# Symmetric squarings: two of four block rows half multiplied, half transposed

**Trace summary.** How to read it: one execution, slowest core, us unless ns; L and a number is a source line. 1 busy time by engine, 2 the same in 40 slices (tenths; PEclk the granted TensorE clock), 3 DMA queues, 4 the chain that set the end, 5 groups by cost and what they waited for, 6 DMA issues and landing times.

```text
span 339.6 us, 5075 instructions; the slowest of 8 cores (338.7 to 339.9 us)
## 1 busy us (share of the span) xinstructions
PE 315.0 (93%) x1693; PEld 226.8 (67%) x1693; DVE 217.5 (64%) x760; ACT 199.4 (59%) x428; POOL 86.9 (26%) x135
## 2 busy tenths in 40 slices
PE   8999999999889997999997999699998999899992
PEld 8876666666433345785576979677685786677772
DVE  1889876844777768322345364792408898799866
ACT  3558777683388845352644445563326438999860
POOL 0748775631000002000001020020002041076562
PEclk9999999999999999799999999979999999999998
DMA  6999200000000000000000000000000007900001
GB/s 208 310 303 318 96 0 2 0 2 0 0 0 1 1 2 0 0 0 0 2 0 0 2 1 2 0 1 2 0 0 1 2 0 157 208 10 2 3 1 62
DMA packets 4393, 14.43 MB, mean 42 GB/s; under 512 B 656, under 2 KB 1168, under 8 KB 3984
## 3 DMA queue, kind: packets, MB, share of 16 engines
q1 hardware_dynamic: 4368, 14.12, 14.5%
HBM read 10.45 MB, written 0.52 MB: 32 GB/s over the span
## 4 chain that ended last, share of the span: by engine, by line
PE 74%; ACT 12%; DVE 10%; issue 2%; POOL 1%; POOLq 0%; DVEq 0%; ACTq 0%
PE PS L1465 8%; PE PS L459 8%; PE PS L1450 8%; PE PS L1521 8%; PE PS L395 7%; PE PS L397 7%; PE PS L396 7%; ACT SM L766 4%; ACT PT L778 4%; PE PS L1534 4%; PE PS L1396 3%; PE PS L411 2%; PE PS L403 2%; ACT GA L669 1%; DVE ST L332 1%
## 5 line engine op out<-in xcount | busy, mean ns | idle before, releaser
L459 PE MATMUL PS<-powers 128*128 128x512 f32 x176 | 53.6, 435 | 7.3 <-DVE powers L516 4.0
L349 POOL TENSOR_TENSOR AFFINE<-VE,MHALF 128x4 f32<-128x4 f32 (+3 forms) x30 | 29.8, 992 | 111.2 <-DVE NMEAN L341 109.1
L459 PEld LDWEIGHTS PS<-powers 128*128 128x128 f32 x176 | 32.3, 194 | 20.3 <-issue 5.4
L669 ACT ACTIVATE GA<-PS,GB 128x128 f32<-128x128 f32 (+3 forms) x72 | 27.4, 425 | 29.0 <-PE PS L1534 16.7
L395 PE MATMUL PS<-mats,hnL 128*128 128x512 f32 x88 | 41.5, 471 | 0.2 <-DVE hnL L938 0.2
L397 PE MATMUL PS<-mats,hnH 128*128 128x512 f32 x88 | 35.1, 399 | 0.0
L396 PE MATMUL PS<-mats,hnH 128*128 128x512 f32 x88 | 35.0, 398 | 0.0
L375 ACT ACTIVATE hn<-XR,AFFINE 128x128 f32<-128x128 f32 x56 | 23.1, 483 | 14.8 <-POOL AFFINE L362 14.7
L1450 PE MATMUL PS<-aggS,W 128*128 128x512 f32 x64 | 30.0, 593 | 0.0
L1465 PE MATMUL PS<-hr,W 128*128 128x512 f32 x64 | 28.8, 605 | 0.0
L635 ACT ACTIVATE hr<-H,AFF 128x512 f32<-128x512 f32 x32 | 24.2, 805 | 4.4 <-PE PS L1465 4.2
(11 more groups left out here) (257 smaller groups left out, 627.6 us busy)
## 6 DMA issues: line engine op xcount, KB each, us to landing
XR<-in_x SPq DMA_DIRECT2D x7, 512.0 KB, 12.0
W<-in_blocks SPq DMA_DIRECT2D x1, 3008.0 KB, 26.7
powers<-qk SPq DMA_DIRECT2D x12, 128.0 KB, 2.4
mats<-qk SPq DMA_DIRECT2D x12, 128.0 KB, 2.4
front<-in_front SPq DMA_DIRECT2D x1, 1112.5 KB, 5.9
adjN<-in_adjN SPq DMA_DIRECT2D x1, 1024.0 KB, 11.4
ROW<-in_rows SPq DMA_DIRECT2D x1, 704.0 KB, 18.7
X<-in_x SPq DMA_DIRECT2D x1, 512.0 KB, 6.7
```

The source lines that it names most:

```text
L349: g.tensor_tensor(ln_of(RSTD, j), ln_of(VE, j), MHALF[:, 0:LN_TILES[j]], ALU.pow).then_inc(ln_rstd, 1)
L459: last = t.matmul(bank(EIG[n % 2]), eig_src(s)[:, m, r * P:(r + 1) * P], eig_src(s)[:, m, :], start=m == 0, stop=m == NT - 1)
L669: a.activation(GA[:, k, gate, 0:width], gate_bank(k, n, gate), ACT.Tanh if gate == 2 else ACT.Sigmoid, bias=GB[:, 4 * (p - 1) + gate:4 * ( ...
```

**Starting point.**

| | us |
|---|---|
| time, median of 3 (lowest to highest) | 341.86 (341.85 to 342.43) |
| profiled execution: time | 342.26 |
| profiled execution: span of the slowest core | 339.9 |
| spans of the 8 cores | 338.7 to 339.9 |
| PE busy | 315.0 (93%) |
| DVE busy | 217.5 (64%) |
| ACT busy | 199.4 (59%) |
| chain that ended last: PE, ACT, DVE | 74%, 12%, 10% |
| L459, the squarings' matmuls: busy, count | 53.6, 176 |
| share of L459 in the chain that ended last | 8% |

**Task.**

```python
h = relu(layernorm(x));  x = x + L0(h, adj)     # aggregation, two linear layers with batch norm
h = relu(layernorm(x));  x = x + L1(h, adj)     # two graph layers, then LSTMs over windows of 1 to 4
h = relu(layernorm(x));  x = x + L2(h, adj)     # two graph layers
h = relu(layernorm(x));  x = x + L3(h, adj, adj)
# in L3:
    eig = jnp.linalg.eigvalsh(L)                # L = adj, 512 x 512
    lam_max = eig[-1] + 1e-08
    L_norm = 2.0 * L / lam_max - jnp.eye(N, dtype=L.dtype)
    ...                                         # graph layer, masked attention, feed-forward
```

**Modification.** In the eight squarings that apply no scale, the blocks r = 2 and 3 are made in another way: the right half (columns 256 to 511) by four float32r matmuls of 256 columns, and the left half by two transposes of 128x128 that read the stored upper rows of the result. These wait for the store of block r = 1.

```diff
-            for m in (2 * half, 2 * half + 1):
-                last = t.matmul(bank(EIG[n % 2]), eig_src(s)[:, m, r * P:(r + 1) * P], eig_src(s)[:, m, :], start=m == 0, stop=m == NT - 1)
+            if r >= NT // 2 and s not in NORMED:
+
+                if half == 0:
+                    right = slice(NODES // 2, NODES)
+                    for m in range(NT):
+                        last = t.matmul(bank(EIG[n % 2])[:, right], eig_src(s)[:, m, r * P:(r + 1) * P], eig_src(s)[:, m, right], start=m == 0, stop=m == NT - 1)
+                else:
+                    wait_kept(pe, NT * s + 2)
+                    last = transposes(bank_tiles(EIG[n % 2]), [eig_dst(s)[:, m, r * P:(r + 1) * P].bitcast(F32) for m in range(NT // 2)])
+            else:
+                for m in (2 * half, 2 * half + 1):
+                    last = t.matmul(bank(EIG[n % 2]), eig_src(s)[:, m, r * P:(r + 1) * P], eig_src(s)[:, m, :], start=m == 0, stop=m == NT - 1)
             if half == 1:
                 last.then_inc(e_done, 1)
```

**Effect.** Run time went up by 0.87%.

| | before | after |
|---|---|---|
| median, us (lowest to highest, runs) | 341.99 (341.85 to 342.43, 4) | 344.68 (344.47 to 344.94, 4) |
| ratio, 95% interval | | 1.0087 [1.0075, 1.0099] |
| profiled execution, time | 342.26 | 344.57 |
| profiled execution, slowest core's span | 339.9 | 342.8 |
| granted clock, mean of the span, 8 cores | 0.986 to 0.995 | 0.969 to 0.984 |

The kernel became 2.7 us slower; 1.5 us faster was forecast. TensorE's busy time hardly moved (315.0 before, 314.3 after), although the changed blocks are shorter: matmuls at half the clock are busy for twice as long, so this sum hides both. So the place has to be looked for.

A forecast was written before the change was run, and what follows sets the result against it. The prediction counted TensorE time where squarings stand between the layers' products, mostly in the chain: 341.86 - 1.5 (squarings 3, 5, 6, 8) + 0.1 (squaring 10), about 340.5 us, within 339.3 and 342.8.

The forecast's parts named there:

- The price of a changed block: Each changed block: four 256-column matmuls 0.46 us plus two transposes 0.22, so 0.68 instead of 0.93, 0.25 us less TensorE time.
- eight products: Weight loads: eight 128-column products with a load each run at 0.11 us apiece, so a load doesn't forbid the 0.46 us.
- What it is worth where TensorE is the limit: Squarings 3, 5, 6 and 8, between the layers' products: eight blocks x 0.25 = 2.0 us, less 0.5, so -1.5 us.
- Behind the store stand 0.90 us where 0.93 stood: nothing: Squarings 0, 1, 2 and 10: block 2's transposes also wait for block 1's store; 0.22 + 0.68 us follow it, no change.
- the strongest way to a slower time: Clock falling at layer 0's second pass: some 4 us at half speed, 2 us lost, about 342.8; slower by over 0.2%: 0.2.
- Squaring 10: One of the four back-to-back squarings; it may lose 0.1 us.

**Why the prediction was wrong.**

The kernel became 2.7 us slower (341.99 to 344.68 us, ratio 1.0087 [1.0075, 1.0099]), where 1.5 us faster was forecast. The main cause lies in squaring 0, which holds two of the sixteen changed blocks: the transposes of its third block (block 2) wait for VectorE's store of its second (block 1). This cost 3.0 us through TensorE's clock and 1.6 us through ScalarE, which stores block 2 and only then makes hr, the input of the second linear layer of layer 0 (its "second pass", 64 matmul instructions). With that wait block 2 is finished 2.0 us later (ScalarE's store of it starts 5.1 us behind the batch norm's statistics instead of 3.1), TensorE has a stretch of 2.0 us with nothing to do and then another of 1.4, where it had one of 1.5 before, and the granted clock falls to 0.50 (1.2 GHz) around the start of the second pass. With the change in squaring 0 alone the kernel took 346.11 us, against 341.86 before; with the change everywhere but in squaring 0 it took 340.40.

- **The price of a changed block: right.** Four 256-column products 0.46 us and two transposes 0.22 instead of 0.93 was the estimate; the chain shows 0.47 for the four products, and from their end to the next layer's product, the place of the two transposes, 0.22 (198.81 to 199.03 us). (The forecast called the LSTM's eight matmul instructions eight products; they are four float32 products of two instructions each. The pace of the loads, which was what it was used for, is the same.)
- **What it is worth where TensorE is the limit: right.** Forecast -1.5 us for squarings 3, 5, 6 and 8; between the same points of the chains before and after, -0.4 us round squaring 3, -0.9 in the LSTM and -0.25 round squaring 8 were measured, and with squaring 0 left in full the whole kernel was 1.5 us faster (341.86 to 340.40).
- **"Behind the store stand 0.90 us where 0.93 stood: nothing": this step failed.** It says that in the squarings made in a row of four the wait costs nothing, since TensorE has as much to do behind VectorE's store of block 1 as before. For TensorE it was right: its last transposes of squaring 0 end about when its last product did. But it counted one engine. ScalarE's program has the store of block 2 ahead of hr. Before, that store started at 93.81 us, ahead of the batch norm's factors, and cost nothing; now it starts at 95.61, behind them, and hr starts at 96.11 instead of 94.63. With the clock held up by filler work (products of TensorE that nobody reads), moving this one store behind the first four hr instructions (and leaving out the filler that had run while TensorE waited for them) took the kernel from 341.66 to 340.08 us: 1.6 us, 1.4 of them the later start of the second pass. A block's completion, which nobody on TensorE waited for, had a reader on ScalarE with urgent work queued behind it.
- **The clock: named as the strongest way to a slower time, but mis-sized.** The forecast had TensorE's idle stretch of 1.47 us in squaring 0 grow by 0.7 us, some 4 us at half speed and so a cost of 2 us if the clock fell, and 342.8 us in all. The stretch grew to 2.0 us, about as forecast; the 1.4 us behind block 3, which came from the late hr, were not in it. The clock fell on all eight cores, on the slowest one between 96 and 104 us (granted 0.60, 0.50, 0.50 and 0.70 in its four stretches of 2 us), and the second pass took 31.6 us there; with hr as late and the clock held up it took 28.9, so the fall cost 2.7 us in it. With 8 filler products inside block 2 and 5 behind block 3, and nothing else changed, the clock stayed at 1.00 from 92 to 104 us and the kernel took 341.66 us: 3.0 us for the clock.
- **The two causes feed each other.** With ScalarE's store moved and no filler, the clock still fell on four of the eight cores and the kernel took 341.45 us; with the store late it fell on all eight. With both taken away it took 340.08 us, 1.9 us under the kernel before (341.94 us beside it), about what the forecast said for a change without side effects.
- **Squarings 1 and 2: +0.1 us together**, although their block 2 waits in the same way (1.2 and 2.4 us idle ahead of the transposes). In squaring 1 ScalarE's store of block 2 stands behind the urgent work, and in both VectorE's store of block 1 was what TensorE waited for before; behind squaring 2 the clock had fallen before the change as well. **Squaring 10**: 0.1 us slower was forecast, no difference can be seen (4.73 us from its first product in the chain to ScalarE's next step, against 4.79 before).

The clock's part agrees with the Trainium skill, "TensorE: Matmul & The Clock Gate", Part 1: The HAM clock gate, by which a monitor passes the full clock or half of it, depending on how busy the engine has been of late; the two levels in the windows are 1.00 and 0.50, and a value between them is a window that holds some of each. The same part says that the monitor runs free of the kernel, so that the number of slow matmuls varies; here it fell on four cores and held on four with the same program.

The 0.3 us lost round squaring 7, which the change doesn't touch, go with the clock on the slowest core. From squaring 7's first diagonal product on VectorE to layer 2's first linear product took 15.0 to 15.1 us on all eight cores before and on six after; on the other two, cores 4 and 5, it took 15.3 and 15.2. These two alone were granted less than 1.00 in four stretches of 2 us in a row there (core 4: 0.67, 0.50, 0.50 and 0.62 from 222 us). No run held the clock up there, so the cause stays argued. Open too is why the second pass took 0.25 us longer with hr late though the clock was 1.00.

**What to carry to other kernels.**

When a piece of work is made to wait, list every engine that takes its result, and what stands behind that take in each engine's own order: a result that nobody needs yet still holds up whatever its store stands in front of. Work that fills gaps on TensorE also holds its clock up, so taking time out of the filler, or splitting it by a wait, can cost more than it saves; price the clock as a term of the sum (here 3.0 us for one fall, against 0.25 us saved per block) wherever idle stretches grow. And a local saving is best applied where it was shown to be on the path: the same edit without squaring 0 is 1.5 us faster than the kernel before (340.40 against 341.86 us).

**What the runs showed of the hardware.**

- The same program on eight cores can meet the clock's fall on some of them: with the whole change and ScalarE's store of block 2 moved behind the first hr, PEclk from 96 to 100 us was 1.00 on cores 1, 2, 5 and 6 and 0.57 to 0.64 on 0, 3, 4 and 7. The time of the kernel is that of its slowest core, and the second pass took 30.33 us there and 28.6 on the four others.
- One fall cost 1.1 to 2.7 us of the second pass: 29.75 to 30.33 us against 28.6 on the four cores of that kernel, and 30.57 to 31.62 us in the change against 28.88 with hr as late and the clock at 1.00.
- Work whose result nobody reads was worth 3.0 us: 13 float32 products of 128 columns, 0.22 us each (344.68 to 341.66 us). A written float32 product is two matmul instructions in the trace: 16 of them were 32 instructions and took 3.57 us.
